# New stage order in the FFN of a cross-attention block, and a two-step spline projection

### What does this kernel compute?

```python
# x (4,512,512), ctx (4,512,256)
query, key = ctx @ Wq.T + bq, ctx @ Wk.T + bk        # 128 wide
attention = softmax(query @ key.T)                   # 512 x 512 for each batch
x = x + layernorm(x) @ attention.T
gate_w, up_w, down_w = (catmull_rom(cp) for cp in (gate_cp, up_cp, down_cp))
h = layernorm(x)
x = x + (silu(h @ gate_w.T) * (h @ up_w.T)) @ down_w.T   # inner width 2048
```

### Which lines change?

The stage list of the FFN is reordered: the four exponentials follow the Silu of tile 7 and precede that of tile 8; `down_basis` has three groups (8, 4 and 4 tiles) in place of four, the first of them behind the last energies; `round_inter` follows its tile at once; `split_x` stands ahead of `down`. `project` is now four float32 matmuls of 64 columns onto the two halves of a bank, a float32r split by ScalarE and VectorE (`zp`), and a new stage `replicate`: two matmuls with a 0/1 matrix (`thrice`) which add the halves and write the sum three times. In the loop TensorE does `replicate` between the two halves of the next batch's `qk`; in the last FFN it stands alone.

```diff
@@ -51,7 +51,7 @@
 HALF = 64
 QUAD = 32
 ORDER = [CLS * w + a for pair in ((1, 3), (0, 2)) for a in range(CLS) for w in pair]
-GROUP = 4
+GROUPS = (range(0, 8), range(8, 12), range(12, 16))
 WIDTH = PERIOD / 4
 S2, S3 = 256.0, 2048.0
 EPS = 1e-5
@@ -137,7 +137,8 @@
     tiles = rows.transpose(1, 0, 2).reshape(MT, P)
 
     u = basis_at(hidden.astype(float), nodes)[0].reshape(CLS, P, G_FN)
-    c["g_basis"] = np.tile(u.transpose(1, 0, 2)[:, :, None], (1, 1, 3, 1)).reshape(P, CLS * G_K).astype(np.float32)
+    c["g_basis"] = np.pad(u.transpose(1, 0, 2), ((0, 0), (0, 0), (0, HALF - G_FN))).reshape(P, CLS * HALF).astype(np.float32)
+    thrice = np.tile(np.pad(np.eye(G_FN), ((0, HALF - G_FN), (0, 0))), (2, 3))
     part = np.arange(G_K) // G_FN
 
     taps = np.stack([np.tile(control(knot[rows[a].ravel()] + np.arange(-2, TAPS - 2)[:, None]), (POWERS, 1)) for a in range(CLS)])
@@ -173,7 +174,8 @@
                         coef[a, q * TAPS + shift + j + 1, 2 * n + s::G_FN] = value
     c["g_power"], c["g_coef"] = power.reshape(P, HID).astype(np.float32), coef.reshape(P, G_K).astype(np.float32)
     c["g_pick"] = pick.reshape(P, 2 * P).astype(BF16)
-    c["ident"] = np.zeros((P, P + 3), np.float32)
+    c["ident"] = np.zeros((P, P + 3 + G_K), np.float32)
+    c["ident"][:, P + 3:] = thrice
     c["ident"][:, 0:P] = np.eye(P)
     c["ident"][:, P] = -1.0 * (np.arange(P) % WROWS // TAPS == 1)
     c["ident"][0:G_K, P + 1], c["ident"][0:G_K, P + 2] = -1.0 * (part == 1), -1.0 * (part == 2)
@@ -232,9 +234,10 @@
 
         wqk = sb("wqk", [P, 2, CTX // P, DK], f32)
         bqk = sb("bqk", [DK, 2], f32)
-        masks = sb("masks", [P, P + 3], f32)
+        masks = sb("masks", [P, P + 3 + G_K], f32)
+        thrice, zp = sb("thrice", [P, G_K], f32r), sb("zp", [P, 2, TOK], f32r)
         ident, g_winlow, g_low = masks[:, 0:P], masks[:, P:P + 1], masks[0:G_K, P + 1:P + 3]
-        g_basis = sb("g_basis", [P, CLS, G_K], f32)
+        g_basis = sb("g_basis", [P, CLS, HALF], f32)
         neghalf = sb("neghalf", [P, NT], f32)
         eps = sb("eps", [P, NT], f32)
         ones = sb("ones", [P, 1, 1], f32)
@@ -335,7 +338,7 @@
             qk_mm qk_done energy_mm max_done exp_done rinv_done prob_done pT_mm ph_done pl_done
             stats1 mv1_done ve1_done rstd1_done nmr_done xh_done xsplit_done xm_mm xm_scaled x1_added
             stats2 mv2_done ve2_done rstd2_done xn2_done xn2T_mm xn2t_copied xn2r_done
-            x1_kept zg_mm zg_hi zg_done g_mm u_mm silu_done mult_done ih_done basis_mm odd_hi odd_done zd_hi zd_done
+            x1_kept zp_mm zp_hi zp_done zg_mm zg_hi zg_done g_mm u_mm silu_done mult_done ih_done basis_mm odd_hi odd_done zd_hi zd_done
             out_mm out_added"""
         s = {n: sem(n) for n in names.split()}
 
@@ -450,6 +453,10 @@
         def ffn(st, b, a=None):
 
             st.project(b)
+            if a is not None:
+                st.between(a)
+            else:
+                st.replicate(b)
             for m in range(4):
                 st.activate(b, m)
             if a is not None:
@@ -458,66 +465,73 @@
                 st.gate_up(b, m)
             for m in range(4):
                 st.round_inter(b, m)
-            for m in range(4, 6):
+            for m in range(4, 8):
                 st.activate(b, m)
                 st.gate_up(b, m)
+                st.round_inter(b, m)
+            if a is not None:
+                for t in range(2):
+                    st.energy(a, t)
+                    st.softmax(a, t)
+            st.gate_up(b, 8)
+            if a is not None:
+                st.energy(a, 2)
+                st.softmax(a, 2)
+            st.gate_up(b, 9)
+            if a is not None:
+                st.energy(a, 3)
+                st.softmax(a, 3)
             st.down_basis(b, 0)
-            for m in range(6, 8):
-                st.activate(b, m)
-                st.gate_up(b, m)
-                st.round_inter(b, m - 2)
+            if a is not None:
+                st.scale(a)
             for m in range(8, 10):
                 st.activate(b, m)
-                st.gate_up(b, m)
-                st.round_inter(b, m - 2)
-                if a is not None:
-                    st.energy(a, m - 8)
-                    st.softmax(a, m - 8)
-            st.down_basis(b, 1)
-            for m in range(10, 12):
-                st.activate(b, m)
-                st.gate_up(b, m)
-                st.round_inter(b, m - 2)
-                if a is not None:
-                    st.energy(a, m - 8)
-                    st.softmax(a, m - 8)
+                st.round_inter(b, m)
+            st.gate_up(b, 10)
             st.odd_split(b)
-            if a is not None:
-                st.scale(a)
-            for m in range(12, 14):
-                st.activate(b, m)
-                st.gate_up(b, m)
-                st.round_inter(b, m - 2)
-            st.down_basis(b, 2)
-            for m in range(14, 16):
-                if a is not None:
-                    st.prob_t(a, m - 14)
-                st.activate(b, m)
-                st.gate_up(b, m)
-                st.round_inter(b, m - 2)
+            st.activate(b, 10)
+            st.round_inter(b, 10)
+            if a is not None:
+                st.prob_t(a, 0)
+            st.gate_up(b, 11)
             if a is not None:
                 st.split_prob(a, 0)
-            st.odd_place(b)
-            st.down(b, 0, range(0, 13))
+            st.activate(b, 11)
+            st.round_inter(b, 11)
+            if a is not None:
+                st.prob_t(a, 1)
+            st.gate_up(b, 12)
+            st.activate(b, 12)
+            st.round_inter(b, 12)
+            if a is not None:
+                st.split_prob(a, 1)
+            st.gate_up(b, 13)
             if a is not None:
                 st.prob_t(a, 2)
-                st.split_prob(a, 1)
-            st.down_basis(b, 3)
-            for m in range(14, 16):
-                st.round_inter(b, m)
+            st.activate(b, 13)
+            st.round_inter(b, 13)
+            st.gate_up(b, 14)
             if a is not None:
                 st.prob_t(a, 3)
-            st.down(b, 0, range(13, 16))
-            if a is not None:
                 st.split_prob(a, 2)
-            st.down(b, 1, range(0, 16))
+            st.activate(b, 14)
+            st.round_inter(b, 14)
+            st.gate_up(b, 15)
+            st.activate(b, 15)
+            st.round_inter(b, 15)
             if a is not None:
                 st.split_prob(a, 3)
                 st.split_x(a)
-                st.xm(a, 0)
+            st.down(b, 0, range(0, 12))
+            st.down_basis(b, 1)
+            st.odd_place(b)
+            st.down_basis(b, 2)
+            st.down(b, 0, range(12, 16))
+            st.down(b, 1, range(0, 16))
+            if a is not None:
                 st.stats(a)
-                st.xm(a, 1)
-                st.xm(a, 2)
+                for t in range(3):
+                    st.xm(a, t)
                 st.mean_shift(a)
                 for t in range(2):
                     st.add_xm(a, t)
@@ -644,7 +658,7 @@
                 def softmax(b, t):
                     act.wait_ge(s["max_done"], NT * b + t + 1)
                     if t == 0 and not (isinstance(b, int) and b == 0):
-                        act.wait_ge(s["zg_mm"], b)
+                        act.wait_ge(s["zp_mm"], b)
                     nc.scalar.activation(prob[:, t], abank[t % 2][:], ACT.Exp, bias=nmax[:, t:t + 1],
                                          accum_out=rsum[:, t:t + 1]).then_inc(s["exp_done"], 1)
 
@@ -698,6 +712,7 @@
                     act.wait_ge(s["ident_in"], 16)
                     nc.scalar.activation(turn_[:, QUAD:P], ident[:, 0:P - QUAD], ACT.Copy).then_inc(s["turn_set"], 1)
                     nc.scalar.activation(turn_[:, 0:QUAD], ident[:, P - QUAD:P], ACT.Copy).then_inc(s["turn_set"], 1)
+                    nc.scalar.activation(thrice[:], masks[:, P + 3:], ACT.Copy).then_inc(s["turn_set"], 1)
 
                 def xm(b, t):
                     pass
@@ -719,6 +734,13 @@
                     pass
 
                 def project(b):
+                    act.wait_ge(s["zp_mm"], b + 1)
+                    nc.scalar.activation(zp[:, 0], zgbank[:], ACT.Copy).then_inc(s["zp_hi"], 1)
+
+                def between(b):
+                    Stages.replicate(b - 1)
+
+                def replicate(b):
                     act.wait_ge(s["zg_mm"], b + 1)
                     if isinstance(b, int) and b == 0 or not isinstance(b, int):
                         act.wait_ge(s["res_done"], RES)
@@ -739,14 +761,14 @@
                     pass
 
                 def odd_split(b):
-                    act.wait_ge(s["basis_mm"], GROUP * b + 2)
+                    act.wait_ge(s["basis_mm"], len(GROUPS) * b + 1)
                     nc.scalar.activation(zd[:, 0], zgbank[:], ACT.Copy).then_inc(s["odd_hi"], 1)
 
                 def odd_place(b):
                     pass
 
```

(38 more changed lines are left out.)

### What did one profiled run look like?

The page is one execution under the profiler, slowest core; times in us unless marked ns, Lnnn a source line. Parts: engine busy times, 40 slices in busy tenths (PEclk is TensorE's granted clock), DMA queues, the critical chain, the costliest instruction groups (busy, mean ns, idle before and its releaser), DMA issues.

```text
span 317.7 us, 3812 instructions
## 1 busy us (share of the span) xinstructions
PE 284.6 (90%) x1244; PEld 177.1 (56%) x1244; DVE 178.9 (56%) x318; ACT 145.9 (46%) x215; POOL 132.7 (42%) x138
## 2 busy tenths in 40 slices
PE   7698499999969979999969889999969699989996
PEld 2232378545534658855535568755526478654674
DVE  1699958865336467724435567714437557544423
ACT  3046532245797503335895403435895322243410
POOL 0589154796523213147523113147525023097520
PEclk9969789999997979999986979999989989999999
DMA  7995060008000000127000000135000000300003
GB/s 203 366 422 214 19 249 0 2 0 313 20 0 2 1 0 2 66 80 316 0 0 0 0 0 0 71 102 223 0 0 0 0 0 0 132 0 0 2 0 132
DMA packets 7209, 23.32 MB, mean 73 GB/s; under 512 B 1184, under 2 KB 2336, under 8 KB 5792
## 3 DMA queue, kind: packets, MB, share of 16 engines
q1 hardware_dynamic: 7200, 23.20, 19.6%
HBM read 19.01 MB, written 4.19 MB: 73 GB/s over the span
## 4 chain that ended last, share of the span: by engine, by line
PE 66%; DVE 12%; ACT 11%; issue 5%; DMA 2%; POOL 1%; SPq 1%; DVEq 0%; ACTq 0%; POOLq 0%
PE bank L1250 9%; PE bank L1270 8%; PE bank L1252 8%; PE bank L1296 7%; PE bank L1210 5%; PE bank L1113 5%; PE bank L1236 5%; PE bank L1211 4%; PE bank L1212 4%; ACT L733 4%; PE bank L1167 3%; PE bank L1303 3%; DVE nmax L804 3%; ACT inter L733 2%; DVE prod L827 2%
## 5 line engine op out<-in xcount | busy, mean ns | idle before, releaser
L1065 POOL TENSOR_TENSOR ih<-inter,ones 128x512 fp32r<-128x512 f32 x64 | 65.6, 1040 | 61.2 <-DVE inter L911 59.9
L911 DVE TENSOR_TENSOR inter<-inter,bank 128x512 f32<-128x512 f32 x64 | 43.5, 687 | 66.8 <-ACT inter L733 66.8
L733 ACT ACTIVATE inter<-bank 128x512 f32<-128x512 f32 x64 | 37.7, 598 | 41.5 <-PE bank L1252 41.3
L1250 PE MATMUL bank<-xh,gate_r 128*128 128x512 f32 x64 | 31.4, 491 | 9.2 <-ACT inter L733 7.8
L1210 PE MATMUL bank<-ph,xh 128*128 128x512 f32 x64 | 27.5, 430 | 8.1 <-DVE xl L838 8.1
L1270 PE MATMUL bank<-inter,d_u 128*64 128x512 f32 x128 | 34.6, 666 | 0.0
L711 ACT ACTIVATE qk<-bank,nmr,rstd 128x512 f32<-128x512 f32 x16 | 12.5, 780 | 42.9 <-PE bank L1212 42.8
L1296 PEld LDWEIGHTS bank<-d_r,ih 128*128 128x128 f32 x256 | 30.6, 192 | 1.7 <-issue 0.8
L1296 PE MATMUL bank<-d_r,ih 128*128 128x192 f32 x256 | 31.1, 274 | 0.0
L1250 PE MATMUL bank<-xh,up_r 128*128 128x512 f32 x64 | 28.0, 438 | 1.2 <-DVE inter L911 1.1
L1211 PE MATMUL bank<-pl,xh 128*128 128x512 f32 x64 | 26.7, 418 | 0.0
(11 more groups left out here) (95 smaller groups left out, 484.5 us busy)
## 6 DMA issues: line engine op xcount, KB each, us to landing
x<-in_x SPq DMA_DIRECT2D x4, 1024.0 KB, 4.9
xT<-in_xT SPq DMA_DIRECT2D x4, 1024.0 KB, 7.0
out<-xres SPq DMA_DIRECT2D x16, 256.0 KB, 2.1
ctxT<-in_ctxT SPq DMA_DIRECT2D x4, 512.0 KB, 7.5
rd<-in_d_r SPq DMA_DIRECT2D x2, 768.0 KB, 5.9
knots<-in_d_knot SPq DMA_DIRECT2D x1, 1280.0 KB, 12.2
d_coef<-in_d_coef SPq DMA_DIRECT2D x1, 1024.0 KB, 14.8
d_pt<-in_d_node SPq DMA_DIRECT2D x1, 1024.0 KB, 17.5
```

What stands on the lines that cost most here:

```text
L733: nc.scalar.activation(inter[:, m], gbank[m % 2][:], ACT.Silu).then_inc(s["silu_done"], 1)
L911: V.tensor_tensor(inter[:, m], inter[:, m], ubank[m % 2][:], ALU.mult).then_inc(s["mult_done"], 1)
L1065: G.tensor_tensor(ih[:, m], inter[:, m], ones[:, 0].broadcast_to([P, TOK]), ALU.mult).then_inc(s["ih_done"], 1)
L1250: mm(dst[m % 2][:], gu_r[n][:, a, w * P:(w + 1) * P], xn2r[:, a], start=True, stop=False)
```

### What were the times without the change?

| | before |
|---|---|
| median of 3 runs | 321.3 us |
| profiled execution | 319.62 us, span 317.7 us |
| PE busy | 284.6 us (90%) |
| DVE busy | 178.9 us (56%) |
| ACT busy | 145.9 us (46%) |
| POOL busy | 132.7 us (42%) |
| mean granted TensorE clock | 0.941 |
| ACT table loads at the Silu (L733) | 15 of 1283 ns |

### What was expected?

TensorE was taken to bound the loop, except around the exponentials, where ScalarE's chain does. Per pass 10.2 - 3 + 1.5 + 1.3, about 10 us, counted as 9; three passes give 27 us: 294 us, range 287 to 303.

### Did it help?

Run time went down by 10.4%.

The changed kernel takes 287.96 us (median of 4 runs, 286.78 to 292.22) against 321.0 us before, a ratio of 0.896 (95% interval 0.892 to 0.900): 33 us less. One of the four, 292.22 us, ran at a lower mean clock (0.964 against 0.976 to 0.982), and the ratio leaves it out; the other three have a median of 287.47 us. In the profiled executions the span fell from 317.7 to 286.6 us.

What follows compares the result with a forecast made beforehand.

Steps and rivals of the forecast that it cites:

- Grouping the exponentials: Loop pass: two table loads instead of eight, with energies, tiles 8 and 9 and an eight-tile basis group (3.7 us) under them.
- ScalarE's alternation: Around the exponentials: Silu and Exp alternate, each switch loads a table for 1.28 us, ScalarE busy 12.45 of 12.80 us.
- The wait at the exponentials: Around the exponentials: TensorE has some 8.3 us of work in 12.80 us, so about 4.5 us are lost.
- The slow clock behind it: Behind the exponentials: mean clock 0.77 over 14.0 us, where full rate needs about 11 us; 3 us more lost.
- The wait for the split of x: After the slow stretch: TensorE busy 2.09 of 4.80 us; the 2.7 us wait goes, covered by down and two basis groups.
- the clock behind it: After the wait for the split of x: the slow clock there goes too, 1.5 us.
- The projection saved: Projection in halves: 1.9 us plus 0.5 us for tripling against 3.68 us, 1.3 us saved, new split hidden under qk.
- The deductions: Taken off a pass's gains: about 3 us of remaining waits, and about 10 us counted as 9 for new clock dips.
- 3 us of waits: New order: about 3 us of waits remain, as VectorE does maxima, scaling and products in series, later close to TensorE's pace.
- new dips of the clock: In each pass: of about 10 us gained only 9 are counted, to allow for new dips of the clock.
- nothing hides the new split: Last FFN: nothing hides the projection's new split, so the projection's saving is eaten there.
- The rival: Loop: VectorE's queue limits, every gate/up tile waits for its product at half clock; gains go, 325 us; chance of slower 0.02.

### Why the prediction held, and where its sizes were off

**The cause of the gain.** TensorE sets the end of each pass, and in two places it waited for a serial chain on ScalarE and VectorE: at the exponentials, and for the split of x (`split_x`) ahead of the mixing (`xm`). Behind each wait its clock was lower. The change puts TensorE's own work over both chains. In the second pass, 70.68 us before and 59.06 us after, TensorE's waits went from 5.5 us (2.7 for the split of x, 2.6 for a Silu, 0.2 for a product) to 0.4 us. The clock cost about 5.1 us before (9.07 us at 0.65, 20.94 us at 0.92 and 12.77 us at 0.98, each length times what is missing to 1) and nothing after, as every stage of that pass is at 1.00. The projection with the next qk went from 6.54 to 5.78 us. That is 5.1 + 5.1 + 0.8 = 11.0 of 11.6 us. Over all three passes the waits went from 17.0 us (8.1 for the split of x, 7.8 for a Silu, 1.1 for a product) to 1.3 us, and the clock (0.95, 0.93 and 0.95 over 69.62, 70.67 and 68.17 us before, 1.00 after) cost about 11.8 us by the same sum. So waits are half of the 31.4 us that the passes gained, and the clock is a good third.

**Each part undone alone.** With the last transposes and the split of x put back late, the kernel took 302.35 us, 14.4 us more than the changed one. With the exponentials again between the Silu stages, but with two tiles and a basis group behind the last of them, it took 300.88 us, 12.9 us more. With the old projection it took 290.65 us, 2.7 us more, which is no more than the spread of its runs. The three add up to 30 of the 33 us; within the three passes of the profiled executions they cost 11.7, 11.6 and 2.0 us, 25.3 of 31.4 us, and the rest of the 30 lies in the prologue, which the first two do not touch, and in the last FFN. What makes up the other 6 us of the passes is not shown.

**Grouping the exponentials is not enough.** The prediction said that grouping helps because tiles 8 and 9 and an eight-tile basis group lie under them. That condition carries the weight: with the exponentials together and the same few table loads, but the basis group ahead of them, the kernel took 313.29 us, 25.3 us more, and TensorE waited 3.5 us for a Silu in each pass. With the exponentials apart and one tile behind the last it took 318.4 us; with two tiles and a basis group there, 300.88 us. So work for TensorE at the end of the softmax was worth 17.5 us with the exponentials apart and 25.3 us with them together; grouping them was worth 5.1 us with that end hardly covered and at most 12.9 us with it covered.

**Table loads.** The prediction blamed ScalarE's alternation, each switch 1.28 us, and counted six fewer in a pass; the loads at the exponentials and the Silu went from 27 to 9, which is that number. With the exponentials apart and uncovered, taking every load away (Exp for Silu) brought 318.4 us down to 307.33 us: 30 loads fewer, 11.1 us, 0.37 us each and not 1.28 us. Two of the ten loads of a pass cost nothing even in the kernel before, where ScalarE stands idle behind them until TensorE is done (loads at 134.19 and 138.56 us, then 2.47 and 2.22 us idle); why the others cost less than their length was not tried. The other 19.4 us remained. So the loads are a part of that stretch's loss, and the order of work the larger one. The Trainium skill (ScalarE: Activation LUTs, "What ACT_TABLE_LOAD costs") gives about 1283 ns for the load and 1380 ns more of drain for every switch. The trace agrees with the first, 1283 ns in every load; of the second it shows nothing in the chain of the kernel before, where an exponential's last instruction ends at 155.15 us, the load starts at 155.17 us, and the Silu starts at 156.47 us, 0.02 us behind the load's end. So a switch is priced at the 1.28 us of the trace here.

**The terms that were mis-sized.** The wait at the exponentials was put at 4.5 us a pass, from three gate/up tiles in a stretch of 12.80 us. The trace of the kernel before has four tiles there (they start at 152.91, 157.06, 158.56 and 161.16 us), and TensorE was idle for 2.8 us of it. The slow clock behind it, put at 3 us, cost 3.2 us in the second pass (9.07 us at 0.65) and about 1.7 us in each of the others (9.0 us at 0.81). The wait for the split of x was 2.7 us as forecast, and the clock behind it cost 1.7 us and not 1.5. The projection saved 0.8 us with the next qk and not 1.3, as its new split is not quite hidden there: the first gate/up matmul's weight load stands idle for 0.58 us until VectorE is done with it, against 0.24 us before. The deductions were off by more, and the other way. 3 us of waits were expected in the new order, and 0.4 us are there; 1 us was set aside for new dips of the clock, and none came. So 13 us of gains less 4 us, 9 us a pass, stood against 10.5 us measured. That the time (287.96 us against 294, range 287 to 303) is no further off is in part luck: gains put too high made up in part for deductions put too high. The cover itself has no slack, as tile 8's Silu ends at 148.23 us and tile 10, which needs it, starts at 148.29 us.

**The last FFN.** That nothing hides the new split there was right, but the saving is more than eaten: its projection up to the first gate/up matmul takes 5.60 us (242.62 to 248.22 us) against 5.14 us before (274.48 to 279.62 us). The reordered tiles without attention gain nothing: the last FFN takes 38.4 us against 38.1 us.

**The rival.** A queue on VectorE that holds every tile and keeps the clock low was the stated way to no gain, at 325 us. VectorE is busy 6.15 of 9.73 us in the stage of the exponentials, 6.27 of 7.38 us in the next and 6.34 of 8.12 us in the one after: close to TensorE's pace, but not over it, and TensorE's waits for a product are 0.4 us a pass.

### What carries over to other kernels?

Where a short serial chain crosses three engines (maximum, exponential, scaling), first look for work of the bound engine that depends on none of it, and put it behind the last instruction that feeds the chain; batching by table set without that gave back 5.1 us here, and 30.4 us with it. Start a chain of splits as soon as its input stands: the last two transposes and their splits, moved to an earlier place, were worth 14.4 us, 11.7 of them in the three passes. Price a wait of TensorE with the slower matmuls behind it, since in the kernel before they cost 11.8 us beside 17.0 us of waits; but look whether another wait stands behind them, which they would only fill.

### What did the runs show of the hardware that was not expected?

TensorE's clock fell behind waits of 1.6 us (to a mean of 0.76 over 7.2 us, in the second pass with the exponentials apart and covered) and 2.6 us (to 0.87 over 12.9 us, in the second pass with the late split of x). Its matmuls then take nearly twice as long: in the kernel before, a gate/up pair behind the wait at the exponentials takes 0.85 us and not 0.46 us. The granted clock goes between 0.50 and 1.00, the two levels of 1.2 and 2.4 GHz. The Trainium skill (TensorE: Matmul & The Clock Gate, "What's actually happening") says that the clock has a throttled default which activity releases, and only two levels. These rows agree with the two levels.

The same idle pattern does not always lower it. In both of those kernels the same wait stood in the first pass too, and the clock stayed at 1.00 behind it. In the kernel with the exponentials apart and covered the first pass was no shorter for that, 63.0 us against 62.9 us in the second, as TensorE then waited 1.6 us for the scaling; with the late split of x it was 62.5 us against 64.1 us.

The last FFN shows the same between two kernels. Its projection and the first tiles behind it, with the basis group moved ahead of the exponentials (stretch, us, busy PE, PEld, DVE, ACT, POOL with their numbers of instructions, clock, DMA share, GB/s):

```profile
262.60:268.20 5.60, 2.64 (x11) 0.74 (x10) 2.94 (x5) 1.20 (x3) 2.14 (x1) 0.93 0.25 94
268.20:273.75 5.55, 5.49 (x13) 4.33 (x14) 1.39 (x3) 1.58 (x3) 3.20 (x3) 0.50 0.00 0
```

and in the changed kernel, where this part of the program is the same:

```profile
242.60:248.20 5.60, 2.62 (x10) 0.74 (x10) 2.91 (x5) 1.20 (x2) 2.19 (x1) 1.00 0.25 94
248.20:253.70 5.50, 5.47 (x21) 3.66 (x22) 2.75 (x4) 2.57 (x5) 4.38 (x4) 1.00 0.00 0
```

TensorE is busy 2.6 of 5.60 us in both, and the 5.5 us behind it ran at 0.50 in one and at 1.00 in the other. It cost the first about 2.8 us (half of 5.55 us). With the exponentials apart and one tile behind the last, that stretch ran at 0.50 too (276.44 to 282.00 us). What decides between them was not tried.

Four float32 matmuls of 64 columns on the two halves of a bank take 1.94 us, four of 102 columns on the whole 3.68 us. That is half, though 64 columns are more than half of 102, and a single one of their pieces takes 592 ns in both kernels: two pieces at a time, one on each half, would give these times.
